# Column groups for the skew and modulation products, two partition halves for the rotation, and a new order of side work

### What is the reference?

```python
v = jax.nn.silu(cond) @ W.T + b              # 2016 skew values for each batch
A = A.at[:, iu, ju].set(v).at[:, ju, iu].set(-v)   # 64 x 64, skew symmetric
R = expm(A)
U, _ = jnp.linalg.qr(P)                      # P is 288 x 64
z = jnp.einsum('btn,nd->btd', x, U)
z_rot = jnp.einsum('btd,bde->bte', z, R)
x = x + jnp.einsum('btd,nd->btn', z_rot - z, U)
# in each of the three layers:
mod = jax.nn.silu(c) @ w_ada + b_ada         # 6 x 288 values for each batch
sh_msa, sc_msa, g_msa, sh_mlp, sc_mlp, g_mlp = jnp.split(mod, 6, axis=-1)
x = x + g_msa * attention(modulate(layernorm(x), sh_msa, sc_msa))
x = x + g_mlp * mlp_or_experts(modulate(layernorm(x), sh_mlp, sc_mlp))
```

### Which lines change?

The skew products of four column ranges go to four groups of 32 output columns of TensorE, one input chunk in each of three steps; the condition is repeated eight times to fill 32 columns. The modulation products go to three groups of 288 values in the same way, six steps a layer. The four batches of the exponential lie as two on partitions 0 to 63 and two on 64 to 127, and the second pair is moved down at the end by a transfer. The transposes of x are taken two to a step, and all starting steps in `side_work` are new. The sizes of the other buffers follow.

```diff
-SKEW_AT, XT_AT, HORNER_AT, SQUARES_AT = 4, 10, 30, 42
-MODS_AT = ((22, 2), (30, 1), (44, 1))
-TURN_AT = (28, 42, 60)
-NSIDE = 4
+SKEW_AT, XT_AT, HORNER_AT, SQUARES_AT = 4, 13, 22, 34
+MODS_AT = (7, 22, 30)
+TURN_AT = (14, 28, 37)
+NG, NV, HB = 4, 3, B // 2
 
 
 def side_work():
 
     at = {k: [] for k in range(D0)}
-    for n in range(NSIDE * NK):
-        at[SKEW_AT + n // 2].append(("skew", n // NK, n % NK))
-        at[XT_AT + n].append(("xt", n // NK, n % NK))
-        for l, (k, per) in enumerate(MODS_AT):
-            at[k + n // per].append(("mods", l, n // NK, n % NK))
+    for c in range(NK):
+        at[SKEW_AT + c].append(("skew", c))
+    for n in range(NK * B):
+        at[XT_AT + n // 2].append(("xt", n // NK, n % NK))
+    for l in range(NL):
+        for n in range(2 * NK):
+            at[MODS_AT[l] + n].append(("mods", l, n // NK, n % NK))
+        for half in range(2):
+            at[TURN_AT[l] + half].append(("turn", l, half))
     at[HORNER_AT - 2].append(("matrix",))
     at[HORNER_AT - 1].append(("scale",))
     for n in range(TAYLOR - 1):
         at[HORNER_AT + n].append(("horner", n))
     for n in range(NSQ):
         at[SQUARES_AT + n].append(("square", n))
-    for l in range(NL):
-        for half in range(2):
-            at[TURN_AT[l] + half].append(("turn", l, half))
     return at
...
+        R2 = sb("rotation_second_pair", [D0, 2, HB, D0])
...
+        HALVES = (slice(0, D0), slice(D0, 2 * D0))
+
+        def pieces(i):
+
+            off, end = i * D0 - i * (i + 1) // 2, (i + 1) * D0 - (i + 1) * (i + 2) // 2
+            at0 = off
+            while at0 < end:
+                g, n = at0 // GW, min(end, (at0 // GW + 1) * GW) - at0
+                yield g, at0 - g * GW, i + 1 + at0 - off, n
+                at0 += n
+
+        NUP = sum(1 for i in range(D0 - 1) for _ in pieces(i))
...
         def load_ada(sp, l):
             sp.dma_start(WAD[l], io[f"ada_w{l}"].rearrange("(c p) n -> p c n", p=KC)).then_inc(s_ad[l], 16)
-            sp.dma_start(bad[:, l % 2, :], io[f"ada_b{l}"].partition_broadcast(B)).then_inc(s_adb[l], 16)
+            rows = io[f"ada_b{l}"].rearrange("(r j n) -> j r n", r=2, j=NV)
+            for j in range(NV):
+                sp.dma_start(bad[32 * j:32 * j + 32, l % 2, :, :], rows[j].partition_broadcast(32)).then_inc(s_adb[l], 16)
 
...
-            sp.wait_ge(s_skp, NG)
+            sp.wait_ge(s_skp, 1)
             load_ada(sp, 1)
 
-            sp.wait_ge(s_sv, NG)
+            sp.wait_ge(s_sv, 1)
             sp.wait_ge(s_clear, 1)
-            off = 0
             for i in range(D0 - 1):
-                n = D0 - 1 - i
-                sp.dma_start(Up[i:i + 1, :, i + 1:D0], sv[:, off:off + n],
-                             allow_slow_non_contiguous=(n == 1)).then_inc(s_up, 16)
-                off += n
+                for g, at0, to, n in pieces(i):
+                    sp.dma_start(Up[i:i + D0 + 1:D0, :, to:to + n], sv[32 * g:32 * g + B, at0:at0 + n],
+                                 allow_slow_non_contiguous=(n == 1)).then_inc(s_up, 16)
             for l in range(NL):
-                sp.wait_ge(s_mr, NSIDE * (l + 1))
-                sp.dma_start(T["gate_rows"][l], mrow[:].rearrange("b (w v n) -> b w v n", w=2, v=3)[:, :, 2, :]).then_inc(s_gr, 16)
+                sp.wait_ge(s_mr, 2 * (l + 1))
+                sp.dma_start(T["gate_rows"][l], mrow[64:64 + B, :, :]).then_inc(s_gr, 16)
                 if l == 0:
-                    sp.wait_ge(s_mp, NSIDE)
+                    sp.wait_ge(s_mp, 2)
                     load_ada(sp, 2)
                     load_attention_weights(sp, io, T, 0)
+            sp.wait_ge(s_R, NSQ + 1)
+            sp.dma_start(R2[:], R[D0:2 * D0, :, :, :]).then_inc(s_r2, 16)
             sp.wait_ge(s_gr, 16 * NL)
+            sp.wait_ge(s_r2, 16)
...
                 if what[0] == "skew":
-                    g, c = what[1:]
-                    if g == 0 and c == 0:
+                    c = what[1]
+                    if c == 0:
                         pe.wait_ge(s_sT, 1)
                         pe.wait_ge(s_w, 16)
-                    if c == 0 and g >= 2:
-                        pe.wait_ge(s_sv, g - 1)
-                    mm = pe.matmul(bank[3 + g % 2][0:B, 0:GW], sT[:, c, :], Wsk[:, c, g * GW:(g + 1) * GW],
-                                   start=(c == 0), stop=(c == NK - 1))
+                    for g in range(NG):
+                        mm = pe.matmul(bank[3][32 * g:32 * g + 32, 0:GW], sT[:, c, :, :].rearrange("p r b -> p (r b)"),
+                                       Wsk[:, c, g * GW:(g + 1) * GW], start=(c == 0), stop=(c == NK - 1))
                     if c == NK - 1:
                         mm.then_inc(s_skp, 1)
...
                 elif what[0] == "mods":
-                    l, g, c = what[1:]
-                    n = NSIDE * l + g
+                    l, r, c = what[1:]
+                    n = 2 * l + r
                     if c == 0:
                         pe.wait_ge(s_ad[l], 16)
                         if n:
                             pe.wait_ge(s_mr, n)
                         else:
-                            pe.wait_ge(s_sv, NG)
+                            pe.wait_ge(s_sv, 1)
                         if l:
                             pe.wait_ge(s_md, 2 * l)
-                    mm = pe.matmul(bank[3][0:B, 0:AW], sT[:, c, :], WAD[l][:, c, g * AW:(g + 1) * AW],
-                                   start=(c == 0), stop=(c == NK - 1))
+                    for j in range(NV):
+                        mm = pe.matmul(bank[3][32 * j:32 * j + 32, 0:C], sT[:, c, :, :].rearrange("p r b -> p (r b)"),
+                                       WAD[l][:, c, (NV * r + j) * C:(NV * r + j + 1) * C], start=(c == 0), stop=(c == NK - 1))
                     if c == NK - 1:
                         mm.then_inc(s_mp, 1)
                 elif what[0] == "turn":
                     l, half = what[1:]
                     pe.wait_ge(s_rep, 2 * l + half + 1)
+                    pe.wait_ge(s_mr, 2 * (l + 1))
                     if l + half:
                         pe.wait_ge(s_md, 2 * l + half)
-                    for n, v in ((2 * half, 3 * half), (2 * half + 1, 3 * half + 1)):
+                    for j in range(2):
+                        at = slice(32 * j, 32 * j + B)
                         for c in range(3):
-                            rows = mrow[:, v * C + c * 128:v * C + (c + 1) * 128] if c < 2 else mrep[:, n, :, :].rearrange("b j r -> b (j r)")
-                            to = (3 * n + c) * B
-                            mm = pe.transpose(bank[3][0:KCH[c], to:to + B], rows, ident[0:B, 0:B])
+                            rows = mrow[at, half, c * 128:(c + 1) * 128] if c < 2 else mrep[at, half, :, :].rearrange("b j r -> b (j r)")
+                            to = (3 * (2 * half + j) + c) * B
+                            mm = pe.transpose(bank[3 + 4 * j][0:KCH[c], to:to + B], rows, ident[at, at])
                     mm.then_inc(s_tp, 1)
                 elif what[0] == "matrix":
-                    pe.wait_ge(s_up, 16 * (D0 - 1))
-                    for b in range(B):
-                        mm = pe.transpose(bank[7][0:D0, b * D0:(b + 1) * D0], Up[:, b, :], ident[0:D0, 0:D0])
+                    pe.wait_ge(s_up, 16 * NUP)
+                    pe.wait_ge(s_md, 2)
+                    for b in range(HB):
+                        for h in HALVES:
+                            mm = pe.matmul(bank[7][h, b * D0:(b + 1) * D0], Up[h, b, :], ident[h, h], start=True, stop=True)
                     mm.then_inc(s_upT, 1)
                 elif what[0] == "scale":
                     pe.wait_ge(s_abs, 1)
-                    pe.matmul(bank[7][0:D0, 256:256 + B * D0], ones64[:], Ab[:].rearrange("p b j -> p (b j)"),
-                              start=True, stop=True).then_inc(s_n1p, 1)
+                    for h in HALVES:
+                        mm = pe.matmul(bank[7][h, 256:256 + HB * D0], ones64[h, :], Ab[h, :, :].rearrange("p b j -> p (b j)"),
+                                       start=True, stop=True)
+                    mm.then_inc(s_n1p, 1)
                 elif what[0] == "horner":
                     n = what[1]
                     pe.wait_ge(s_h, n + 1)
-                    for b in range(B):
-                        mm = pe.matmul(bank[4][0:D0, b * D0:(b + 1) * D0], A[:, 1, b, :], hor[:, n % 2, b, :],
-                                       start=True, stop=True)
+                    for b in range(HB):
+                        for h in HALVES:
+                            mm = pe.matmul(bank[4][h, b * D0:(b + 1) * D0], A[h, 1, b, :], hor[h, n % 2, b, :],
+                                           start=True, stop=True)
                     mm.then_inc(s_hp, 1)
                 elif what[0] == "square":
                     n = what[1]
                     if n == 0:
                         pe.wait_ge(s_h, TAYLOR)
-                        for b in range(B):
```

(118 more changed lines are left out.)

2 lines of the change are left out of this document (1 added, 1 removed).

### What does the profiler show before the change?

The page is one execution under the profiler, slowest core; times in us unless marked ns, Lnnn a source line. Parts: engine busy times, 40 slices in busy tenths (PEclk is TensorE's granted clock), DMA queues, the critical chain, the costliest instruction groups (busy, mean ns, idle before and its releaser), DMA issues. The chain is left out here.

```text
span 1910.2 us, 28438 instructions
## 1 busy us (share of the span) xinstructions
PE 1658.2 (87%) x10090; PEld 801.8 (42%) x10090; DVE 1184.6 (62%) x2541; ACT 1036.8 (54%) x1950; POOL 461.5 (24%) x770
## 2 busy tenths in 40 slices
PE   7799967788887996888877999999999688887898
PEld 2335624223223663323323566666666322332465
DVE  4566644677675674667775664554444677677565
ACT  1311103577775663676775555555546377767553
POOL 2111131334434014324434000000002333444100
PEclk9999998799999998899999999999999799999999
DMA  5130002211101103001102101020100211010000
GB/s 145 41 77 1 1 1 62 55 29 38 32 8 36 46 1 88 23 24 31 38 1 84 36 1 62 1 62 1 35 1 14 75 38 28 16 35 1 29 26 25
DMA packets 43390, 64.49 MB, mean 34 GB/s; under 512 B 12921, under 2 KB 30977, under 8 KB 43251
## 3 DMA queue, kind: packets, MB, share of 16 engines
q1 hardware_dynamic: 38450, 59.82, 11.6%
q0 software_dynamic: 4800, 2.87, 0.6%
HBM read 38.76 MB, written 2.39 MB: 22 GB/s over the span
## 5 line engine op out<-in xcount | busy, mean ns | idle before, releaser
L1321 DVE TENSOR_REDUCE a_minus_max<-a_mx 128x2 f32<-128x1024 f32 x384 | 466.9, 1224 | 183.8 <-PE a_mx L1211 179.1
L1092 ACT ACTIVATE a_exp_scores<-a_st 128x512 f32<-128x512 f32 x768 | 417.2, 598 | 150.9 <-PE a_st L1228 138.9
L1911 DVE TENSOR_TENSOR m_hidden_parts<-m_hidden,m_hidden_parts 128x512 f16<-128x512 f32 x216 | 148.7, 690 | 294.5 <-ACT m_hidden L1724 294.3
L1724 ACT ACTIVATE m_hidden_parts<-m_hidden,mlp_b 128x512 f16<-128x512 f32 x216 | 148.2, 686 | 196.7 <-PE m_hidden L81 196.6
L1785 PE MATMUL m_out<-m_w_even,m_hidden_parts 128*128 128x288 f16 x1728 | 232.1, 286 | 0.0
L81 PE MATMUL m_hidden<-h_mlp_parts,w_parts 128*128 128x512 f16 x864 | 216.3, 387 | 8.2 <-PEq L821 8.2
L1228 PE MATMUL a_st<-q_stack,k_stack 55*128 55x512 f16 x768 | 152.4, 389 | 74.3 <-ACT a_exp_scores L1092 72.4
L1240 PE MATMUL a_av<-a_exp_scores,a_v_with_ones 128*32 128x512 f32 x1536 | 206.6, 612 | 2.5 <-ACT a_o_T L1099 2.5
L1211 PE MATMUL a_mx<-k_stack,q_stack 54*128 54x512 f16 x768 | 156.5, 402 | 50.7 <-DVE a_minus_max L1321 32.3
L1785 PEld LDWEIGHTS m_out<-m_w_even,m_hidden_parts 128*128 128x128 f16 x1728 | 169.0, 98 | 64.8 <-issue 0.6
L1228 PEld LDWEIGHTS a_st<-q_stack,k_stack 55*128 55x128 f16 x768 | 41.8, 93 | 292.8 <-ACT a_exp_scores L1092 195.3
(11 more groups left out here) (300 smaller groups left out, 2447.3 us busy)
## 6 DMA issues: line engine op xcount, KB each, us to landing
k_stack<-qk_parts SPq DMA_DIRECT2D x252, 36.0 KB
raw_weights<-in_w SPq DMA_DIRECT2D x6, 1152.0 KB, 5.7
q_stack<-qk_parts SPq DMA_DIRECT2D x108, 54.0 KB
ada_weights<-in_ada_w SPq DMA_DIRECT2D x2, 1944.0 KB, 15.2
raw_weights<-in_w SPq DMA_DIRECT2D x3, 1296.0 KB, 6.4
m_w_raw<-in_w SPq DMA_DIRECT2D x3, 1296.0 KB, 6.5
raw_weights<-in_qkv_w SPq DMA_DIRECT2D x3, 864.0 KB, 5.1
raw_weights<-in_w SPq DMA_DIRECT2D x18, 144.0 KB, 6.1
```

The lines of the kernel that those rows point to most:

```text
L1092: act.activation(E[:, U % 2, hd, :], st_slots[n % NST][:], ACT.Exp, scale=float(D) ** -0.5 / ROW_ONE).then_inc(s_str, 1)
L1321: dve.tensor_reduce(MX[:, (4 * b + p // 2) % 2, :].rearrange("p (i j) -> p i j", i=2)[:, :, at0:at0 + 1].squeeze(2), mx_slots[MM[key] % 2] ...
L1724: a = act.activation(to, hb[f % 3][:], ACT.Gelu_apprx_tanh, bias=b1[:, n, f:f + 1], scale=1.0 / WS)
L1911: dve.tensor_tensor(Hs[:, 1, f % 3, :], g32[:, F % 2, :], Hs[:, 0, f % 3, :], ALU.subtract).then_inc(s_hs, 1)
```

### What were the times without the change?

| | |
|---|---|
| median of 3 runs | 1907.71 us |
| profiled execution: time, span | 1911.91 us, 1910.2 us |
| PE busy, whole span | 1658.2 us (87%) |
| last of the 64 norms begins | 246.97 us |
| first GpSimd operation of the next stage | 307.27 us |
| TensorE, VectorE busy in 178 to 230 us | 51.89 us, 34.22 us |
| granted TensorE clock, 178 to 230 us | 1.00 |
| moves of the skew values, 63 issues | from 46.81 us, 39.49 us long |

### Did it help?

Faster: a run takes 1.6% less time than it did.

The kernel after takes 1879.78 us (median of 4 runs, 1878.44 to 1881.99), the kernel before 1907.64 us beside it: a ratio of 0.9835, interval 0.9811 to 0.9859, 27.9 us less. In a second comparison of the same two kernels the medians were 1887.34 and 1914.20 us: 0.9852 (0.9829 to 0.9875), 26.9 us less. In microseconds the two intervals are 27 to 36 us and 24 to 33 us. The kernel before was itself 6.6 us slower in the second comparison, so gains are given as differences within one comparison.

The account below looks back on a forecast made before the run. The prediction took 64 serial reflection steps to bound the kernel until about 250 us; 58 steps at 3.03 us plus costs put the last norm at 214 us, 33 us less, giving 1875 us, range 1866 to 1889 us.

Parts of the forecast that it names:

- What bounds a step: Reflection steps, until about 250 us: TensorE side work beyond roughly 2.1 us in a step shows in full.
- The main cause: Skew and modulation products: in different column groups they run together, four skew about 1.8 us, a modulation step about 1.1 us.
- The strongest opposite case: Skew and modulation products: fp32 products in different column groups do not overlap, and the kernel ends near 1923 us.
- The halves: Squares of the matrix exponential: a square falls from 1.97 us to about 1.0 us and hides behind the step.
- The sum of the steps: Reflection steps: last norm at 197 us from 58 steps, 214 us with the added costs, in place of 246.97 us.
- The wait for the first layer's modulation weights: Step 7: the modulation weights are not yet there, a cost of 1.5 us.
- the six steps with two groups of transposes: ScalarE late by 1.1 us in six steps, 0.5 us more in two, 7.6 us; turns in two steps 2.6 us.
- Building and scaling the matrix: Side work in the reflection steps: building and scaling the skew matrix costs 2 us.
- the first square: Side work in the reflection steps: the first square costs 2 us.
- the other turns: Turns outside the steps with two transpose groups: a cost of 1.2 us.
- the bare step: Reflection steps from the sixth norm at 21.33 us: 58 steps at a mean of 3.03 us, before added costs.
- Everything later stays as it is: After the reflection steps: the tail gains small VectorE operations, under 1 us, and everything later is unchanged.

### Why was the prediction right, and where it was not?

The prediction was 1875 us, 1866 to 1889 us. The kernel measured 1879.78 us, and 1887.34 us in a second comparison: 27.9 and 26.9 us under the kernel before, with intervals of 27 to 36 and 24 to 33 us. The length of the reflection steps is told below by the last norm, the start of GpSimd's root in the last of the 64 steps, which came at 246.97 us before and 213.06 us after.

**What bounds a step, right.** It said that a reflection step takes 2.9 to 3.2 us while TensorE's side work stays under about 2.1 us, and the excess above that beyond it. With the three modulation products of a step made to run one after another, 3.19 us of work gave a step of 4.35 us in place of 3.22 us, a bound of 2.06 us; two other kinds of step give 2.2 us.

**The main cause, right.** fp32 products in different column groups run side by side: four skew products in 1.91 us, where two took 3.52 us, and three modulation products in 1.18 us. Taking the overlap away from the modulation products alone, with the same schedule and sums, moved the last norm from 213.06 to 240.41 us. Of these 27.35 us 0.8 us lies before the first step; what is left of the 33.91 us that the steps gained is 6.56 us. The kernel took 1905.19 us, 8.8 us less than the kernel before in the same comparison. This is the worth of the overlap in the new order; it is no share of the 33.91 us, since the halves alone, in the old order, save 16.02 us, and column groups in the old order were not run. Nor was the skew part undone by itself: the six steps beside two skew products took 4.7 to 4.9 us before, and the three beside four products take 3.2 to 3.3 us after, about 9 us in all. The reading came from the attention, where four products of 32 output columns take 0.61 us and count as one instruction each; it carried over to the fp32 products here, which count as two. The strongest opposite case, no overlap in fp32 and 1923 us, did not occur.

**The halves, smaller than they look.** Here the four batches of the matrix exponential lie as two pairs on two halves of the partitions. The products of one squaring fell from 1.97 to 1.12 us, near the 1.0 us predicted. But undoing the partition halves costs 5.40 us in the steps (and nothing in the median, 29.4 us under before), and adding them alone to the kernel before saves 16.02 us: in the old order twelve squares share a step with modulation work, in the new one two, and a whole square alone leaves a step at 3.0 us.

**The sum of the steps, right in total, off in its terms.** The last norm was forecast at 214 us and came at 213.06 us; that it came so close is luck, as errors of about 3 us and more cancel. The wait for the first layer's modulation weights was put at 1.5 us and cost about 3.5 us: TensorE stood 4.24 us, and with these products two steps later the last norm came 3.4 us earlier. The other way, the six steps with two groups of transposes, turns included, were put at 7.6 + 2.6 = 10.2 us over bare steps and measured 25.37 us in all, 6.6 us over six of 3.13 us. Building and scaling the matrix was put at 2 us and measured about 0.6 us, the first square at 2 us and measured 1.5 us, and the other turns, put at 1.2 us, cost about 0.3 us. And the bare step was put at a mean of 3.03 us: the 49 steps outside these terms take 3.08 us, which makes 3 us more over 58 steps. So the terms come to about 4 us less than forecast and the bare steps to 3 us more.

**"Everything later stays as it is", true of the work, not of the time.** This is where the kernel's number missed its middle by 5 us. The next stage began 34.89 us earlier, 1 us better than the steps alone, so the tail, which was to grow by up to 1 us, had not grown. With 34.89 us kept to the end the kernel would have taken 1873 us, but the medians differ by 27.9 and 26.9 us. The interval of the first comparison still holds 34.89 us, that of the second ends at 33 us. The later stages have the same 9148 TensorE instructions and took 1605.65 us in place of 1600.66 us in the profiled execution, and 1614.50 us in another execution of the same kernel. Over eight profiled executions of the kernels here their length went with the time lost to the granted clock: 56.8 us lost with 1597.89 us, 80.5 us lost with 1614.50 us. That the change itself lowers the clock is not shown: a variant with one group of transposes a step kept 37.2 us, and one with modulation two steps later 35.5 us. Why the kernel after fell short by 7 and 8 us stays open.

### What carries over to other kernels?

Where a serial chain leaves gaps on an engine, find the size of the gap first (here 2.1 to 2.2 us of TensorE in a 3.0 to 3.2 us step): work under it cost nothing here, and work over it showed in full. So products with few output columns belong side by side, and by this bound are best spread so that each gap is filled just below its size; no run varied the spread of the products alone. Two changes that remove the same excess do not add (here the halves were worth 16.02 us alone and 5.40 us beside the rest), so measure each alone and each undone. When side work gets shorter on TensorE, look at who empties it next. The Trainium skill says in "TensorEngine Tiling (Array Packing)", PSUM Bottleneck, that tiling speeds up TensorE but not the evacuation. Here the same limit showed without tiling: the first pair of transposes took 1.94 us on TensorE, but three copies on ScalarE made the step 4.06 us.

### What was not expected of the hardware?

Executions of the same kernel differ enough to hide a third of such a gain: the kernel after took 1891.27 us at a mean granted TensorE clock of 0.958, and 1878.44 us at 0.969. The mean alone does not tell the time, as the variant with modulation two steps later took 1876.42 us at 0.912 and 1884.13 us at 0.961. In the first 260 us, with TensorE busy between 63% and 96% of each window of 50 or 60 us, the granted clock was 1.00, full speed, in both kernels.
